# Zeros for TensorE in the opening of a four-layer kernel

**Profiler page.** The page is one execution under the profiler, slowest core; times in us unless marked ns, Lnnn a source line. Parts: engine busy times, 40 slices in busy tenths (PEclk is TensorE's granted clock), DMA queues, the critical chain, the costliest instruction groups (busy, mean ns, idle before and its releaser), DMA issues.

```text
span 782.9 us, 15683 instructions
## 1 busy us (share of the span) xinstructions
PE 688.5 (88%) x5118; PEld 510.3 (65%) x5118; DVE 465.7 (59%) x1347; ACT 327.3 (42%) x689; POOL 381.2 (49%) x502
## 2 busy tenths in 40 slices
PE   4999999999898968889878799999999689999990
PEld 2666666566666657878766545555554389999990
DVE  2566877787677667676656667676653523324326
ACT  2344455445333232222212456667764244444440
POOL 5213176566537524555551365555555414454452
PEclk9999999999889789999997899999999979999996
DMA  6811111221101457776756000000000478877769
GB/s 164 258 12 10 10 28 26 30 30 25 32 12 35 126 166 237 215 225 204 212 165 173 0 18 21 28 29 21 24 28 27 123 234 258 270 238 246 227 196 285
DMA packets 102120, 91.34 MB, mean 117 GB/s; under 512 B 52953, under 2 KB 85849, under 8 KB 101721
## 3 DMA queue, kind: packets, MB, share of 16 engines
q1 hardware_dynamic: 86375, 68.80, 32.4%
q0 software_dynamic: 8640, 17.84, 6.4%
q10 hardware_dynamic: 7025, 3.70, 1.9%
HBM read 69.13 MB, written 22.72 MB: 117 GB/s over the span
## 4 chain that ended last, share of the span: by engine, by line
PE 53%; DVE 18%; issue 8%; DMA 5%; POOL 4%; ACT 4%; SPq 4%; another core or an unknown queue 3%; POOLq 0%; DVEq 0%; ACTq 0%
PE pair L1352 27%; PE pair L1640 10%; PE pair L1355 8%; DVE sm L1116 3%; DVE smax L1112 3%; POOL xs_sorted L553 2%; DMA xr<-xs_sorted 2%; PE pair L1458 2%; PE pair L1692 2%; PE pair L1473 2%; ACT xa L663 2%; DMA y_tok<-ysb,xr 1%; DMA xa<-y_tok 1%; DVE bns L1062 1%
## 5 line engine op out<-in xcount | busy, mean ns | idle before, releaser
L626 POOL DMA_INDIRECT y_tok<-ysb,xr x142 | 137.6, 969 | 145.5 <-DVE ysb L1032 116.3
L553 POOL DMA_INDIRECT xs_sorted<-xa,slot_i x128 | 130.2, 1017 | 93.5 <-DVE slot_i L939 59.0
L1352 PE MATMUL pair<-xT,w_all 128*128 128x256 f32 (+1 forms) x640 | 142.9, 369 | 0.0
L1640 PE MATMUL pair<-w_all,hT 128*128 128x128 f32 x852 | 110.8, 279 | 10.1 <-DVE hT L1019 10.0
L1352 PEld LDWEIGHTS pair<-xT,w_all 128*128 128x128 f32 x640 | 112.6, 201 | 10.4
L1640 PEld LDWEIGHTS pair<-w_all,hT 128*128 128x128 f32 x852 | 108.1, 195 | 15.1 <-issue 12.0
L801 ACT ACTIVATE hT<-pair,w_all 128x256 f32<-128x256 f32 (+1 forms) x160 | 62.0, 448 | 78.6 <-PE pair L1352 78.1
L1011 DVE COPY xT<-pair 128x256 f32<-128x256 f32 (+1 forms) x80 | 31.5, 394 | 104.9 <-PE pair L1355 88.7
L797 ACT ACTIVATE hg<-pair,w_all 128x256 f32<-128x256 f32 (+1 forms) x80 | 31.7, 447 | 93.5 <-PE pair L1352 68.3
L1112 DVE TENSOR_REDUCE smax<-pair 128x8 f32<-128x616 f32 x64 | 50.5, 788 | 33.2 <-PE pair L1352 32.8
L1352 PE MATMUL pair<-xeT_all,w_sh 128*128 128x512 f32 x128 | 69.2, 623 | 0.0
(11 more groups left out here) (194 smaller groups left out, 1100.5 us busy)
## 6 DMA issues: line engine op xcount, KB each, us to landing
w_all<-in_w SPq DMA_DIRECT2D x40, 578.0 KB
w_all<-in_w SPq DMA_DIRECT2D x40, 450.0 KB
xa<-y_tok SPq DMA_DIRECT2D x32, 256.0 KB, 5.6
xr<-xs_sorted SPq DMA_DIRECT2D x62, 130.0 KB
y_tok<-ysb,xr POOLq DMA_INDIRECT x142
xs_sorted<-xa,slot_i POOLq DMA_INDIRECT x128
out<-x_sb ACTq DMA_DIRECT2D x8, 256.0 KB, 3.1
xs_sorted<-in_pads SPq DMA_DIRECT2D x12, 130.0 KB, 4.3
```

Source lines behind the costliest of these rows:

```text
L553: g.indirect_dma_start(xs_dram[l], bass.IndirectOffsetOnAxis(ap=slot_i[:, i:i + 1], axis=0), xa[:, GT * c + j // TOPK, j % TOPK, :], None) ...
L626: g.indirect_dma_start(y_dram[l], bass.IndirectOffsetOnAxis(ap=xr[u % NXR][:, t, P:P + 1].bitcast(I32), axis=0), ysb[u % NYB][:, t, :], None)\
L1352: return mm(out_, l_, r_, start=True, stop=True)
L1640: last = mm(bank[4 + k][:, t * P:(t + 1) * P], hT[k][:, c, t * P:(t + 1) * P], chunk(w, nu + c, P), start=(c == 0), stop=(c == nc_ - 1))
```

**Timings so far.**

- median of 3 runs: 782.66 us (781.25 to 784.82)
- profiled execution: 784.91 us
- its span in the profile: 782.9 us
- mean granted clock of TensorE: 0.942
- PE busy: 688.5 us (88%)
- DVE busy: 465.7 us (59%)
- PE, DVE on the chain that ended last: 53%, 18%

**Computes.**

```python
x = x + _L0_xattn_ref(_layernorm(x), ctx_1024, ctx_1024, Wq, bq, Wk, bk, Wv, bv, Wo, bo)
# inside: q, k, v = Q @ Wq.T + bq, K @ Wk.T + bk, V @ Wv.T + bv, split into 16 heads of 8
score = einsum('bhqd,bhkd->bhqk', q, k) / sqrt(d_k)
out   = einsum('bhqk,bhkd->bhqd', softmax(score), v)
x = x + _L0_ffn_ref(_layernorm(x), ...)
x = x + _L1_xattn_ref(_layernorm(x), ctx_1024, ...)
x = x + _L1_ffn_ref(_layernorm(x), ...)
```

**Patch.** VectorE fills a 128x128 tile `warm` with zeros ahead of its first wait. `busy(n, reps, b)` multiplies that tile by itself, repeated `reps` times, `n` times over, into bank 3 or 6; the results are not read. Three such products of 512 columns stand ahead of the loop, four of 256 columns in steps -3 and -2, and four of 512 columns behind the turns of tiles 0 and 1. In group 0, each turn of the normed input waits for its own tile instead of all four; ScalarE signals each tile for that. The signal of the table load, which nothing waits for, is dropped.

```diff
+        warm = sb("warm", [P, P])
...
-            s_.activation(table[:], ones_row[:, 0:1], ACT.Exp).then_inc(S("table"), 1)
+            s_.activation(table[:], ones_row[:, 0:1], ACT.Exp)
...
                 for t in range(GT):
                     last = normed(0, t, dst[:, t * P:(t + 1) * P], x_sb[:, GT * u + t, :])
+                    if l == 0 and u == 0 and t < GT - 1:
+                        last.then_inc(S("xn_tile"), 1)
                 last.then_inc(S(f"xn_ready{l}"), 1)
...
+                link(v.memset(warm[:], 0.0))
                 dve.wait_ge(S("x_in0"), 16)
...
-                def turns4(b, src, name):
-                    for t in range(GT):
-                        last = turn(tile(bank[b], t), tile(src, t))
-                    last.then_inc(S(name), 1)
+                def busy(n, reps, b=3):
+
+                    for _ in range(n):
+                        one(bank[b][:, 0:reps * P], warm[:], warm[:].unsqueeze(1).to_broadcast([P, reps, P]))
...
                 def input_turned(u):
-                    pe.wait_ge(S("xn_ready0"), u + 1)
                     if u == 0:
                         pe.wait_ge(S("cst_in"), 16)
                     else:
                         pe.wait_ge(S("v_kept"), u + 1)
-                    turns4(7, xn0, "xnT_done0")
+                    for t in range(GT):
+                        if u == 0 and t < GT - 1:
+                            pe.wait_ge(S("xn_tile"), t + 1)
+                        else:
+                            pe.wait_ge(S("xn_ready0"), u + 1)
+                        last = turn(tile(bank[7], t), tile(xn0, t))
+                    last.then_inc(S("xnT_done0"), 1)
...
+                pe.wait_ge(S("route"), 1)
+                busy(3, 4)
                 for T in range(-GT, NT):
                     v, s = divmod(T, GT)
+                    if T == -3:
+                        busy(1, 2)
                     if live(v):
                         score(T, 1)
                     if s == 1 and live(v - 2):
                         logits(v - 2)
                     if live(v):
                         turns(T, (0, 1))
+                    if T in (0, 1):
+                        busy(1, 4, 6)
...
                     if live(v):
                         turns(T, (2, 3))
+                    if T in (0, 1):
+                        busy(1, 4, 6)
...
                     if s == 2 and live(v - 1):
                         project(v - 1)
+                    if T == -2:
+                        busy(1, 2)
                     if s == 2 and live(v + 1):
                         query(v + 1)
+                    if T == -2:
+                        busy(1, 2)
...
                     if T == -3:
                         pe.wait_ge(S("bv_wide"), 1)
                         one(bank[6][:, 0:P], rden[:], wo0).then_inc(S("bv_done"), 1)
                         pe.wait_ge(S("dve_const"), 4)
+                        busy(1, 2)
```

**Outcome.** Change in run time: -0.46%.

The changed kernel takes 778.40 us in the median of 20 runs (773.63 to 782.14), the kernel before 781.58 in 20 runs beside it (775.73 to 787.01). The ratio is 0.9954, 95% interval 0.9935 to 0.9972: by it 3.6 us faster, with 2.2 to 5.1 in the interval (the two medians are 3.2 apart). The profiled execution took 779.32 us, with a span of 777.3.

What follows compares the result with a forecast made beforehand. TensorE at half its later pace was taken to bound the stretch from first matmul to sixth score. Weighing two cases nearly alike, about 6 us gained (776.7) and about 2 (780.7), gave 778.4 us, range 774.5 to 783.0.

Steps and rivals of the forecast that it cites:

- two cases, 776.7 and 780.7: Opening up to the sixth score: faster pace holds, about 6 us gained, or falls after the first score, about 2; weighed nearly alike.
- The main cause: TensorE, first matmul to sixth score: zeros bring the faster pace early, a score taking 0.79 us instead of 1.40.
- The opening: Stretch 6.25 to 15.10 us: loses 0.9 at the query, some 1.5 at matmuls ahead; first score near 12.6.
- The fills: Four products of zeros behind the turns, 1.17 us each: take back about 1.5, VectorE's 1.74 hiding only part of turns and fill.
- the 2.53 reckoned: Half tile at the faster pace: score 0.79 plus 1.74 us idle for VectorE, against 3.14 at the slow pace.
- about 6 us in all, 776.7: First case, pace holds to the sixth score: opening gain plus another 5 us or so, less fills' 1.5, all reaching the end.
- The second case: Unfilled wait between first two scores: pace falls, fills take 2.07 us each until it returns, about 2 us gain remain, 780.7.
- The slower end: Pace never comes early: four half tiles with fills cost 4.80 us instead of 3.14, 6.6 in all, 789.3; slower by over 0.5%: 0.08.

**Why the prediction was right, and which step of it failed.**

The prediction named 778.4 us, and 778.40 was measured. That is partly luck. It was a mean of two cases, 776.7 and 780.7, and neither ended as it was reckoned; and it was counted from 782.66, the median of three runs before, where twenty gave 781.58. The gain was forecast at 4.3 us and measured at 3.6, within the 0.5% to which the prediction gave 0.40, against 0.52 for more.

**The main cause was forecast.** Zeros multiplied from 1.05 us on bring TensorE's faster pace before the first real matmul. A score takes 0.79 us from the first one on, where before it took 1.40 until 34 us. The Trainium skill, on the page "TensorE: Matmul & The Clock Gate", in its part 1 on the clock gate, says that the throttled clock is the default and that activity releases it; the trace agrees, 1.40 us at first and 0.79 later. Without any zeros, the turns by tile alone, the kernel took 0.9995 times as long as before (0.9963 to 1.0028): no gain is left without the zeros, though this interval still meets that of the change (0.9935 to 0.9972) at its edge. In that execution the pace came too, but only at the query (12.16 us), and was gone at the second score. With the zeros of the opening alone the ratio was 0.9958, that of the whole change, 0.9954.

**The opening was sized well.** The first score was forecast near 12.6 us and started at 12.70 (15.10 before). The stretch up to the sixth score was to gain about 6 us in all, and gained 6.69.

**The fills cost about what was reckoned.** Four products of 512 columns behind the turns were to take back 1.5 us, at 1.17 each. One took 1.02 us. The first and the third were free: behind them the next score still waited 0.18 us for VectorE (at 17.75 and 23.07), and from the second score to the third it was 2.52 us, against the 2.53 reckoned for a half tile without a fill. Behind the other two TensorE waited for nothing. The second put off the score at 20.54 by about 0.3 us, since VectorE had subtracted by 20.22, and the fourth the sum at 25.34 by 0.95 (it stood from 24.39 to there), together some 1.2 us (an estimate from these rows).

**The step that failed is "about 6 us in all, 776.7".** It took the gain at the sixth score for a gain at the end, and left out what the sooner tiles run into. The weighted sum of tile 4 needs group 1's values, whose twelve transfers stand on SyncE's queue behind the padding and landed at 51.54 us. Before, the sum began at 54.93 without a wait. Now TensorE was there 6.7 us sooner and waited 3.33, and the matmuls behind the wait ran at a granted clock of 0.50 (1.2 GHz): 1.45, 1.58 and 1.51 us against 0.86, 0.84 and 1.10. Of 6.69 us, 1.76 were left at the fourteenth score. How much room the values had could mostly be read ahead: in the trace before the last of these transfers was issued at 48.1 us, so with 0.85 for the issue and the 2.28 to land of the trace after (an estimate from the rows of both) the values were there near 51.2, some 3.7 us before they were used.

**The second case, a fall at the wait between the first two scores, was right in kind and mis-sized.** It did not happen in the profiled execution of the change. It did in two others that have the same opening: with the value transfers moved ahead, and with no fills behind the turns, the scores took 1.40 us again, from 17.90 and 17.50 us on. The sixth score then started at 30.7, and 3.8 us were left at the fourteenth, not the 2 forecast: with the fills in, only two of the four ran slow (1.46 and 1.91 us, where 2.07 each was reckoned), and the pace was back by 25 us; without the fills it stayed away until about 30 us, but there were none to pay for.

So in the traces the first 60 us kept either 1.76 us (the pace holds, the values are late) or 3.8 (the pace falls, the values are in time), and the measured 3.6, with 2.2 to 5.1 in its interval, lies among these; that it comes from just such a mixture of executions is argued, not shown. With the open wait filled and the values sent ahead of the padding neither loss was there: 6.45 us at the fourteenth score, and 0.9908 for the whole kernel (0.9873 to 0.9943).

**The slower end, a pace that never comes early, did not occur** in any trace with zeros.

Open stays how often an execution loses the pace at that wait, since one execution of each kernel was traced, and how much of the wait for the values reaches the end. With the open wait filled in both, the kernels without and with the early transfers were 3.55 us apart at the fourteenth score and still 3.47 at the last statistics of the first layer (236.03 and 232.56 us), but their ratios were 0.9923 and 0.9908, and the intervals overlap. What lies behind the opening moves single executions by more than the change: two that agreed within 0.04 us at the fourteenth score ended at 775.08 and 782.04 us, and one of them lost 3.1 us on the other between 177 and 194 us, where the granted clock from 184 to 190 was 0.70 in it and 1.00 in the other.

**What to carry to other kernels.**

When a stretch is made faster, look at what it runs into: list the transfers that the next tiles need, with the time at which they land and the time at which they are used, since the smallest difference caps the gain. If an engine is to be kept busy for its pace, find the longest wait that is still open; here the pace held in both traces with 1.6 us of zeros in the one wait of 1.74, while no gain was shown for four fills of 512 columns at places that hold other matmuls already, and two of them cost time.

**What the runs showed of the hardware.**

- The granted clock reads 1.00 up to 33 us in the trace before, where a score takes 1.40 us, and 0.50 from 52 to 55 us in the trace after, with like durations. The first slow stretch shows only in the durations of the matmuls.
- Zeros brought the pace. The six passes of zeros at the start took 4.25 to 5.49 us in the five traces that have them, with the same text and the same start at 1.05: the moment at which the pace came was not the same in each execution. In the three traces without zeros the matmuls were slow until 33 us in two, and until the query at 12.16 in the third.
- The pace also fell behind short waits. In the trace before, a wait of 1.31 us ahead of 211.00 was followed by a score of 1.40 us; the wait of 1.73 to 1.74 us between the first two scores was followed by a fall in three of the four traces in which the pace was up and that wait open, and not in the fourth. Much shorter ones came ahead of a fall too: 0.56 to 0.60 us between 175 and 183 us in seven of the eight traces, and 0.48 ahead of 151.76 in the eighth, where a later one of 0.58 was followed by none.
